# Ten instead of eight tiles of source rows by single-row loads, in groups set apart, one of them shared with GpSimd

## The diff under test

Three groups (188, 190 and 192) instead of two (190 and 191) get rows by single-row loads, the third only for its first two tiles; its other two are gathered by GpSimd into the same buffer. ScalarE loads 70 partitions instead of 88, and SyncE 58 instead of 40. Each load of a row is for one of ten tiles instead of eight, so ScalarE issues 700 loads and SyncE 580. In the edge pass SyncE issues 5 of them an iteration instead of 9; in the message loop it issues 2 a group up to group 110, and the rest evenly up to group 185. The indices of the ten tiles are copied behind the others in `src_cols`, so that a partition's ten lie side by side.

```diff
--- before.py
+++ after.py
@@ -74,11 +74,14 @@
 RAW_LOOPS = 3
 P1_PEELED = Q_LOOPS + RAW_LOOPS
 MLP_CHUNK = N // (P1_LOOPS + 1)
-FAR = tuple(range(NG - BODY - 2, NG - BODY))
-FAR_T = len(FAR) * TPG
-FAR_BY_ACT = 88
+FAR = (188, 190, 192)
+MIXED, MIXED_T = FAR[-1], 2
+FAR_T = (len(FAR) - 1) * TPG + MIXED_T
+FAR_END = FAR[0] - 2
+FAR_BY_ACT = 70
 BACKLOG = 110
-FAR_P1 = 9 * (P1_LOOPS - P1_PEELED - 1)
+FAR_RATE = 5
+FAR_P1 = FAR_RATE * (P1_LOOPS - P1_PEELED - 1)
 HW = WIN + C + 1
 
 
@@ -161,7 +164,7 @@
 
         xs = sb("xs", [P, 4, 2 * GROUP], bf16)
 
-        src_idx = sb("src_idx", [P, NTILES], i32)
+        src_idx = sb("src_idx", [P, NTILES + FAR_T], i32)
         bases = sb("bases", [1, NG + len(q_first_tiles())], i32)
         row_base = sb("row_base", [ROWS, 11], i32)
         row_first = sb("row_first", [ROWS, 11])
...
@@ -380,7 +384,7 @@
 
         def far_before(g):
 
-            return sum(f <= g for f in NEAR + FAR)
+            return sum(f <= g for f in NEAR + FAR if f != MIXED)
 
         def slot(g):
 
@@ -392,7 +396,15 @@
 
         def pool_groups():
 
-            return [g for g in range(RAW, NG) if g not in NEAR + FAR]
+            return [g for g in range(RAW, NG) if g not in NEAR + FAR or g == MIXED]
+
+        def by_gather(g):
+
+            return tiles(0, g) - (MIXED_T if g == MIXED else 0)
+
+        def gathers_to(m):
+
+            return sum(16 * by_gather(pool_groups()[n]) for n in range(m % 4, m + 1, 4))
 
         def part_blocks(c):
 
@@ -441,16 +453,15 @@
         def far_part(g, first, rows, early):
 
             def due(h):
-                late = (rows - first - early * BACKLOG) * (h - BACKLOG) // (FAR[0] - BODY - BACKLOG)
+                late = (rows - first - early * BACKLOG) * (h - BACKLOG) // (FAR_END - BACKLOG)
                 return first + (early * h if h <= BACKLOG else early * BACKLOG + late)
 
-            return range(due(g), due(g + 1)) if g < FAR[0] - BODY else ()
+            return range(due(g), due(g + 1)) if g < FAR_END else ()
 
         def far_indices(engine, p):
 
-            at_tile = FAR[0] * TPG
             _, at_node = nc.values_load_multi_w_load_instructions(
-                src_idx[p:p + 1, at_tile:at_tile + FAR_T], [engine], min_val=0, max_val=N,
+                far_idx[p:p + 1, 0:FAR_T], [engine], min_val=0, max_val=N,
                 skip_runtime_bounds_check_because="a node of an edge, below N by the kind of input")
             return at_node
 
@@ -586,7 +597,7 @@
             for i in range(P1_PEELED + 1, P1_LOOPS):
                 load_p1(i)
                 for n in range(FAR_P1):
-                    if n // 9 == i - P1_PEELED - 1:
+                    if n // FAR_RATE == i - P1_PEELED - 1:
                         load_far(n)
             load_p1(P1_LOOPS, P1_TAIL)
 
@@ -636,7 +647,7 @@
                         sp.dma_start(w3q[M1:M1 + TWIN, j, k, :],
                                      q_table[bass.ds(at_node[g % 2 * q_per_group(g) + k], TWIN), :]).then_inc(
                                          q_in[j], 16)
-                    for n in far_part(g, FAR_P1, (P - FAR_BY_ACT) * FAR_T, 0):
+                    for n in far_part(g, FAR_P1, (P - FAR_BY_ACT) * FAR_T, 2):
                         load_far(n)
                     for c in part_step(g, -2):
                         sp.wait_ge(pre_added, RING)
@@ -676,11 +687,14 @@
 
                 for t in range(tiles(0, g)):
                     tile = g * TPG + t
-                    row_gather(slot(g) * TPG + t, table, src_idx[:, tile:tile + 1], done)
-
-            def row_gather(tile, table, idx, done):
+                    if g != MIXED:
+                        row_gather(ring, slot(g) * TPG + t, table, src_idx[:, tile:tile + 1], done)
+                    elif t >= MIXED_T:
+                        row_gather(far, FAR.index(g) * TPG + t, table, src_idx[:, tile:tile + 1], done)
+
+            def row_gather(rows, at, table, idx, done):
                 nc.gpsimd.indirect_dma_start(
-                    out=ring[:, tile * C:(tile + 1) * C], out_offset=None, in_=table,
+                    out=rows[:, at * C:(at + 1) * C], out_offset=None, in_=table,
                     in_offset=bass.IndirectOffsetOnAxis(ap=idx, axis=0)).then_inc(done, 16)
 
             pool.wait_ge(src_first, 16)
@@ -703,7 +717,7 @@
                     wait(pool, pre_added, slot_freed(g))
                     if n >= 4:
 
-                        pool.wait_ge(gather_done[n % 4], 64 * (n // 4))
+                        pool.wait_ge(gather_done[n % 4], gathers_to(n - 4))
                     gather(g, p_table, gather_done[n % 4])
             with pool.Else():
                 pool.wait_ge(q_stored, 16 * NQ)
@@ -714,13 +728,13 @@
                     pool.wait_ge(gen_dst, g * 32 + 32)
                     pool.sem_inc(gen_claimed, 1)
                     for t in range(TPG):
-                        row_gather(t, p_table, src_idx[:, t:t + 1], gen_rows)
-                        row_gather(TPG + t, q_table, gen_i[:, t:t + 1], gen_rows)
+                        row_gather(ring, t, p_table, src_idx[:, t:t + 1], gen_rows)
+                        row_gather(ring, TPG + t, q_table, gen_i[:, t:t + 1], gen_rows)
 
 
         @block.scalar
         def _(act):
-            act.dma_start(src_idx[:, RAW * TPG:NTILES], src_cols[:, RAW * TPG:NTILES]).then_inc(src_in, 16)
+            act.dma_start(src_idx[:, RAW * TPG:], src_cols[:, RAW * TPG:]).then_inc(src_in, 16)
             act.dma_start(pk[:, :], packed).then_inc(consts_in, 16)
             act.dma_start(we5[:, :], w_edge).then_inc(we_in, 16)
             act.dma_start(dst_i, dst_rows).then_inc(dst_in, 16)
...
@@ -1516,7 +1531,8 @@
         "x_rows": x,
         "x_nodes": x_pad.reshape(NB, P, C).transpose(1, 0, 2),
         "x_t": x.T,
-        "src_cols": src_pad.reshape(IDX_W, TILE).T,
+        "src_cols": _np.concatenate([src_pad.reshape(NTILES, TILE), *(src_pad.reshape(NG, TPG, TILE)[g] for g in FAR)]).T[
+            :, 0:NTILES + FAR_T],
         "src_near": _np.stack([src[g * GROUP:(g + 1) * GROUP] for g in NEAR]),
         "dst_cols": dst_pad.reshape(NTILES, TILE).T,
         "dst_rows": dst_far.reshape(ROWS, ROW_F),
```

More of the change, by code:

```diff
@@ L188, in graph_layer @@
         ln_w = ln_buf[:, 1, :].rearrange("p (s b) -> p s b", s=6)
-        far = ln_buf[:, :, :].rearrange("p a f -> p (a f)")[:, 0:FAR_T * C]
+        far = ln_buf[:, :, :].rearrange("p a f -> p (a f)")[:, 0:len(FAR) * TPG * C]
         ident_b = sb("ident_b", [P, P], bf16)
@@ L208, in graph_layer @@
         flag = sb("flag", [1, 1], i32)
+        far_idx = src_idx[:, NTILES:NTILES + FAR_T]
         ln_rstd, ln_mean, ln_shift = ln_w[:, 3, :], ln_w[:, 4, :], ln_w[:, 5, :]
@@ L1328, in add_gathered @@
                     dve.wait_ge(pre_summed, g + 1)
+                    if g >= RAW and (g not in NEAR + FAR or g == MIXED):
+                        m = g - RAW - far_before(g)
+                        dve.wait_ge(gather_done[m % 4], gathers_to(m))
                     if g in NEAR:
@@ L1333, in add_gathered @@
                     elif g in FAR:
-                        dve.wait_ge(far_in[g - FAR[0]], 16 * P * TPG)
-                        rows = far[:, (g - FAR[0]) * (TPG * C):(g - FAR[0] + 1) * (TPG * C)]
-                    else:
-                        if g >= RAW:
-                            m = g - RAW - far_before(g)
-                            dve.wait_ge(gather_done[m % 4], 64 * (m // 4) + 16 * tiles(0, g))
+                        k = FAR.index(g)
+                        dve.wait_ge(far_in[k], 16 * P * (MIXED_T if g == MIXED else TPG))
+                        rows = far[:, k * (TPG * C):(k + 1) * (TPG * C)]
+                    else:
                         rows = ring[:, slot(g) * (TPG * C):slot(g) * (TPG * C) + n]
```

## What the kernel has to compute

```python
def _mlp(h, W, b, gamma, beta):
    h = jax.nn.relu(h @ W + b)
    mu = jnp.mean(h, axis=0)
    var = jnp.mean(jnp.square(h - mu), axis=0)
    return gamma * (h - mu) * jax.lax.rsqrt(var + EPS) + beta

h = jnp.maximum(_layernorm(x, axis=-1), 0.0)
node_feat = _mlp(h, W_node, b_node, g_node, beta_node)
edge_feat = _mlp(edge_attr, W_edge, b_edge, g_edge, beta_edge)
row, col = (edge_index[0], edge_index[1])          # src, dst
message = jnp.concatenate([h[row], h[col], edge_feat], axis=1)
message = _mlp(message, W_msg, b_msg, g_msg, beta_msg)
agg = jax.ops.segment_sum(message, col, num_segments=node_feat.shape[0])
return x + agg + node_feat
```

## Baseline

| what | before |
|---|---|
| time, median of 3 runs | 961.51 us (960.25 to 962.40) |
| the profiled execution's own time | 961.07 us |
| its span | 959.3 us |
| busy: PE, DVE, ACT, POOL | 757.8, 697.9, 372.5, 705.8 us |
| gathers by GpSimd with `p_table` | 698 of 945 ns |
| row loads by ScalarE, by SyncE | 704, 320 |

### Profiler output for the unedited kernel

The page is one execution under the profiler, slowest core; times in us unless marked ns, Lnnn a source line. Parts: engine busy times, 40 slices in busy tenths (PEclk is TensorE's granted clock), DMA queues, the critical chain, the costliest instruction groups (busy, mean ns, idle before and its releaser), DMA issues.

```text
span 959.3 us, 22069 instructions
## 1 busy us (share of the span) xinstructions
PE 757.8 (79%) x5328; PEld 611.8 (64%) x5410; DVE 697.9 (73%) x1686; ACT 372.5 (39%) x651; POOL 705.8 (74%) x750
## 2 busy tenths in 40 slices
PE   2744696676529999987899988889799799798677
PEld 1604572222219999986787767778688587677663
DVE  8577868878845666688887777777787787786345
ACT  3743597666504555555422212222122222222220
POOL 6777777777777777777777777777777777777770
PEclk9856796656559999999999999999899999999899
DMA  9576523333453333444332222322223233223323
GB/s 303 128 273 180 134 71 81 78 74 81 104 140 72 73 77 72 94 118 97 83 68 60 66 58 55 71 58 68 59 56 72 59 65 75 60 60 66 66 49 107
DMA packets 85244, 87.01 MB, mean 91 GB/s; under 512 B 56033, under 2 KB 60785, under 8 KB 84996
## 3 DMA queue, kind: packets, MB, share of 16 engines
q0 software_dynamic: 23872, 36.72, 18.7%
q1 hardware_dynamic: 59116, 47.33, 17.8%
q10 hardware_dynamic: 2136, 1.62, 0.6%
HBM read 67.72 MB, written 14.54 MB: 86 GB/s over the span
## 4 chain that ended last, share of the span: by engine, by line
PE 27%; POOL 23%; issue 18%; DMA 10%; DVE 8%; SPq 7%; ACT 5%; ACTq 1%; DVEq 1%; another core or an unknown queue 0%; POOLq 0%
POOL ring L682 23%; PE pd L1038 8%; PE pc L1021 7%; DMA ring<-p_table,src_idx 6%; SPq L577 3%; PE pc L913 3%; PE pb L1051 2%; PE pa L955 2%; SPq L563 2%; DMA xs<-x_stack 2%; DMA big_a<-zeros 2%; DVE ring L1395 2%; ACT r_sb L797 1%; SPq L452 1%; PE pa L1001 1%
## 5 line engine op out<-in xcount | busy, mean ns | idle before, releaser
L682 POOL DMA_INDIRECT ring<-p_table,src_idx x698 | 659.9, 945 | 212.9 <-issue 202.2
L1038 PE MATMUL pd<-hm 128*97 128x129 f32 (+4 forms) x1564 | 324.6, 290 | 2.1 <-ACT hm L845 2.1
L1021 PE MATMUL pc<-w3q,r_sb 128*128 128x96 f32 x1564 | 286.4, 266 | 28.9 <-ACT hm L845 12.0
L1021 PEld LDWEIGHTS pc<-w3q,r_sb 128*128 128x128 f32 x1564 | 253.9, 194 | 43.6 <-issue 32.3
L835 ACT ACTIVATE r_sb<-pa 128x512 f32<-128x512 f32 x196 | 116.6, 595 | 369.8 <-PE pa L1001 165.8
L1051 PE MATMUL pb<-ring 128*128 128x288 bf16 x1372 | 193.1, 296 | 45.7 <-DVE ring L1384 41.2
L1341 DVE TENSOR_TENSOR pc<-pc,ring 128x384 f32<-128x384 f32 x194 | 109.4, 564 | 157.5 <-PE pc L1021 82.9
L1395 DVE TENSOR_TENSOR ring<-ring,pb 128x896 bf16<-128x896 f32 x196 | 203.0, 1080 | 0.0
L1038 PEld LDWEIGHTS pd<-hm 128*97 128x97 f32 x1564 | 199.8, 168 | 3.0 <-ACT hm L845 3.0
L1051 PEld LDWEIGHTS pb<-ring 128*128 128x128 bf16 x1372 | 135.9, 101 | 97.0 <-DVE ring L1395 53.2
L1240 DVE BATCH_NORM_STATS2 edge_st<-r_sb 96x512 f32 (+1 forms) x196 | 121.4, 675 | 36.1 <-ACT r_sb L797 34.7
(11 more groups left out here) (126 smaller groups left out, 487.9 us busy)
## 6 DMA issues: line engine op xcount, KB each, us to landing
ln_buf<-p_table ACTq DMA_DIRECT2D x704, 0.4 KB
ring<-p_table,src_idx POOLq DMA_INDIRECT x698
xs<-x_stack SPq DMA_DIRECT2D x98, 72.0 KB
w3q<-q_table SPq DMA_DIRECT2D x394, 11.2 KB
x_stack<-ring SPq DMA_DIRECT2D x6, 980.0 KB
xs<-x_stack SPq DMA_DIRECT2D x98, 60.0 KB
ln_buf<-p_table SPq DMA_DIRECT2D x320, 0.4 KB
ring<-in_x_nodes SPq DMA_DIRECT2D x5, 480.0 KB, 8.6
```

The costliest lines, as they stand in the source:

```text
L682: nc.gpsimd.indirect_dma_start(out=ring[:, tile * C:(tile + 1) * C], out_offset=None, in_=table, in_offset=bass.IndirectOffsetOnAxis(ap=id ...
L1021: last = nc.tensor.matmul(pc[:, j % 2, t * C:(t + 1) * C], r_sb[:, j % 2, t * TILE:(t + 1) * TILE], w3q[:, j, t * q_per_group(g) // TPG, : ...
L1038: last = nc.tensor.matmul(pd[0:M1, j % 2, WIN - window(g):HW], hm[:, j, t, WIN:HW], hm[:, j, t, WIN - window(g):HW], start=(t == 0), stop= ...
```

## Timing with the edit

Run time stayed within half a per cent, down by 0.27%.

| what | before | after |
|---|---|---|
| median of 12 runs each, on one chip | 961.06 us (960.25 to 962.40) | 958.74 us (958.12 to 959.16) |
| ratio after to before | | 0.9973, 95% interval 0.9964 to 0.9982 |
| span of the profiled execution | 959.3 us | 957.1 us |

What follows compares the result with a forecast made beforehand. The prediction took GpSimd's unbroken row gathers to bound the kernel. Two gathers fewer at 1.25 us take off 2.5 us, so 961.5 - 2.5 = 959.0 us, with 957.6 to 961.0 us expected.

Steps and rivals of the forecast that it cites:

- GpSimd bounds the kernel: Whole kernel: GpSimd's row gathers follow one another from first to last, 1.25 us a tile; the message loop only follows.
- The size, 2 x 1.25 = 2.5 us: GpSimd's chain: ten tiles taken from it instead of eight, so two gathers fewer at 1.25 us, 2.5 us off.
- The places of the groups: End of message loop: with gatherless groups standing singly, the loop is back at GpSimd's heels by the last; whole gain arrives.
- The edge pass: Edge pass: 85 of SyncE's row loads there instead of 153; shortening it gains nothing, as GpSimd gathers straight through.
- SyncE's cost: Late message loop, per group: about 1.2 us of row loads beside 1.9 us of window loads, within GpSimd's 5.0 us.
- The prediction's rival: Ten late groups: added loads, 0.75 us each, hold up SyncE's window loads, 7.5 us, giving 966.5 us; chance of slower 0.09.

## Review

### Why the prediction was right

**Main cause.** The change made the kernel 2.32 us faster (ratio 0.9973) because GpSimd, which gathers rows without a pause almost from the start to the end, issues two gathers fewer: 696 instead of 698, at 1.25 us each. With the number of tiles by single rows put back to eight, and everything else of the change kept, the kernel took 0.9996 of the time before (0.9987 to 1.0005): the gain was gone. That run kept the shorter edge pass and a mean granted clock of 0.927 (changed kernel 0.932, before 0.891), so neither of them made the gain.

**GpSimd bounds the kernel.** This step held. In the changed kernel no wait ahead of a gather from the table was longer than 0.3 us, and the last adds waited for gathers (3.52 and 1.60 us). Other engines' shares of busy time say little here: TensorE was busy for 79% of the span and GpSimd for 74%, and yet GpSimd's unbroken sequence of gathers set the end.

**The size, 2 x 1.25 = 2.5 us.** This held: the last gather began 2.64 us earlier, the last add 2.33 us, and the median fell by 2.32 us. The chain behind the last add took 19.9 us before and 20.03 us after, at a granted clock of 0.99 in both.

**The places of the groups.** The prediction said that the groups without gathers, standing singly, would let the loop be back at GpSimd's heels by the last group. It was back, and it didn't depend on the groups standing apart: side by side at 190 to 192 they gave 0.9973 (0.9963 to 0.9984), and the last add waited for a gather there too.

**The edge pass.** The prediction said that making it shorter would gain nothing, since GpSimd gathers straight through it. For the time this held: with nine row loads an edge iteration as before, the ratio was 0.9971. What it overlooked is that the shorter pass starts the message loop 20.5 us earlier and so pays for a slower loop. With nine an iteration the loop reached GpSimd only at the last group.

**SyncE's cost: the term that was mis-sized.** The prediction put 1.2 us of row loads beside 1.9 us of window loads into the 5.0 us that GpSimd needs for a group, which left almost two. In the trace after, two groups took SyncE's queue 9.89 us of GpSimd's 10.0 us. From the start of one row of its timeline to the next, the row loads took 2.59 + 1.52 = 4.11 us of that, 2.1 us a group; the window loads 2.45 + 2.04 = 4.49 us, 2.2 us a group; and an edge load with the reading of the windows' indices 1.29 us, which the prediction left out. Two things made the row loads dear. One takes 0.41 us from start to start, not 0.32 us: four in a row last 1.46 us where two last 0.64 us. And the reading of a partition's row indices is a price of its own, 1.24 us for ten and 0.80 us for eight; the prediction took it for a price of the loads beside it, 0.75 us each, and left it out of the 1.2 us. From 800 to 900 us the queue waited 0.2 us for TensorE, before 8.4 us. The time didn't show any of it, because the queue just kept GpSimd's pace. That it did was luck: the room that the prediction counted on wasn't there, and the trace of before already had 8.25 us of this queue for two groups.

How near this was to the edge, two runs show. With all twelve tiles of the three groups by single rows (696 loads by SyncE instead of 580), GpSimd's last gather began at 931.80 us, and yet the kernel took 1.8% longer than before. With ten tiles and 700 loads by SyncE, with fewer by ScalarE, it took 3.0% longer, so SyncE was the engine that was full. The prediction's rival, that row loads hold up SyncE's window loads, was thus real; its onset lies somewhere in the 116 loads between 580 and 696.

The Trainium skill, "DMA: Bandwidth & Descriptors", section "Issuing engines are not separate DMA queues", says that starting transfers on several engines saves only the time that a sequencer takes to start them, usually small beside the transfer. The trace agrees on what is saved: the change takes 1.25 us for each tile from GpSimd and gives SyncE 260 more row loads. On the size this kernel differs from the usual case: 1.25 us is about a third of the 3.59 us from the start of the last gather to the add that waited for its rows, and as each gather is issued behind the one before it, the issuing set the end. GpSimd's transfers kept the 16 DMA engines busy for only 15.9% of the span.

### What to carry to other kernels

Where one engine issues without a pause from the start to the end, its number of instructions times its pace makes up most of the kernel's time (here 744 gathers at 1.25 us, 696 from the table and 48 in the node part, are 930 of 957 us), and taking an instruction away is worth about that pace, as long as the other engines keep up. The engine that takes the work over has to be counted in full, with address reads and the gaps between its issues, over a stretch of its own timeline: a sum of the durations alone showed room for almost 2 us a group here that wasn't there. Before taking the next step of the same kind, look at how long the helper still waits for others: here that had gone from 8.4 us to 0.2 us late in the loop, and the next step turned the sign.

### What the runs showed that was not expected

SyncE's single-row loads set the pace of two stages that do not seem to be theirs. In the edge pass nine instead of five an iteration moved the start of the loop from 265 to 289 us. Early in the loop, where SyncE now issues two of them a group and issued none before, a group took 2.36 us instead of 1.90 us (groups 10 to 60, from the times of the adds), and SyncE's waits for TensorE from 300 to 400 us fell from 30.8 to 0.5 us; no run changed these early loads alone. Neither showed in the time of the kernel as long as the loop had caught up with GpSimd by its last group.

Reading more row indices in one instruction did not always take longer. On SyncE the median was 0.80 us for eight, 1.24 us for ten, the same to 0.01 us in every run with that number, and 1.04 us in the one run with twelve. Why ten are the dearest stays open, and so does what reading twelve for the ten tiles would bring, as no run tried it.
